# Order of TensorE's instructions within a period of a spiking delta-rule recurrence

### What does this kernel compute?

```python
h = silu(causal_conv(rms(x)))                       # (B, T, 128), T = 2048
q, k, v = heads(h @ Wq), heads(h @ Wk), heads(h @ Wv)   # 8 heads x 64; q, k normalised
drive = heads(h @ Wspike)
alpha_base = heads(silu(h @ Wau + bau) @ Wad + bad)
beta_base = h @ Wbeta + bbeta                       # the token part of beta

def step(carry, ins):
    s, mem = carry
    qt, kt, vt, dt, at, bt = ins
    mem = 0.9 * mem + dt
    spike = (mem > 0.5)                             # hard value, forward
    mem = mem - spike * 0.5
    alpha = sigmoid(at + asp * spike)
    beta = sigmoid(bt[..., None] + sum(spike * bsp, -1))   # token part + spike part
    active = any(spike);  alpha = where(active, alpha, 1);  beta = beta * active
    s = s * alpha[..., None]
    s = s + (beta * kt)[..., None] * (vt - kt @ s)[:, :, None, :]
    return (s, mem), qt @ s
```

### Which lines change?

Beta's token part becomes the first contribution to its PSUM bank and waits for the bank's previous reader; the spike part becomes the last and waits for the spikes. In TensorE's period loop, the full-array products (beta's halves, the k and v projections, the drive's projection, the square sums) change places with tile products. The second half of the v projection moves to the start of the next period, before `elements(p + 1, 2)`. ScalarE's eviction of v moves to behind the eviction of the w matrices. No product is added or removed.

```diff
--- before.py
+++ after.py
@@ -1020,18 +1020,19 @@
                     elif u in (4, 5):
 
                         if u == 4:
-                            pe.wait_ge(q["au_ready"], g + 1)
                             pe.wait_ge(q["spikes"], 2 * g + 2)
                         for m in share(u, 4, 2, M):
-                            pe.matmul(slot(bank(CHAIN), m), bsp_blocks[:, m, :], slot(spk[:], m), start=(m == 0),
-                                      stop=False, skip_group_check=True)
+                            ins = pe.matmul(slot(bank(CHAIN), m), bsp_blocks[:, m, :], slot(spk[:], m), start=False,
+                                            stop=(m == M - 1), skip_group_check=True)
+                        if u == 5:
+                            ins.then_inc(q["beta_mm"], 1)
                     elif u in (6, 7):
+                        if u == 6:
+                            pe.wait_ge(q["au_ready"], g + 1)
                         for m in share(u, 6, 2, M):
-                            ins = pe.matmul(slot(bank(CHAIN), m),
-                                            wbeta_rep[:, 2 * m:2 * m + 2, :].rearrange("p h d -> p (h d)"), x,
-                                            start=False, stop=(m == M - 1), skip_group_check=True)
-                        if u == 7:
-                            ins.then_inc(q["beta_mm"], 1)
+                            pe.matmul(slot(bank(CHAIN), m),
+                                      wbeta_rep[:, 2 * m:2 * m + 2, :].rearrange("p h d -> p (h d)"), x,
+                                      start=(m == 0), stop=False, skip_group_check=True)
                     elif u in (8, 9):
                         if u == 8:
                             pe.wait_ge(q["spikes"], 2 * g + 2)
@@ -1096,6 +1097,7 @@
                 pe.wait_ge(q["cleared"], 2)
                 for p in range(FIRST_PERIOD, LAST_PERIOD):
                     run(matrices, p - 1, 23)
+                    run(fronts, p + 1, 27)
                     run(elements, p + 1, 2)
                     run(state, p - 2, 30)
                     run(output, p - 2, 0)
@@ -1103,13 +1105,13 @@
                     run(state, p - 1, 0)
                     run(output, p - 2, 1)
                     run(matrices, p, 1)
+                    run(elements, p + 1, 6)
                     run(matrices, p, 2)
                     run(state, p - 1, 2)
+                    run(elements, p + 1, 7)
                     run(matrices, p, 3)
                     run(elements, p + 1, 4)
                     run(elements, p + 1, 5)
-                    run(elements, p + 1, 6)
-                    run(elements, p + 1, 7)
                     run(state, p - 1, 4)
                     run(matrices, p, 4)
                     run(elements, p + 1, 8)
@@ -1131,30 +1133,31 @@
                     run(output, p - 2, 16)
                     run(state, p - 1, 12)
                     run(output, p - 2, 18)
-                    run(fronts, p + 2, 14)
                     run(state, p - 1, 14)
                     run(matrices, p, 11)
+                    run(fronts, p + 2, 14)
                     run(matrices, p, 12)
                     run(output, p - 2, 19)
                     run(state, p - 1, 16)
                     run(output, p - 2, 20)
+                    if not gives(p - 2):
+                        run(fronts, p + 2, 23)
                     run(fronts, p + 2, 16)
                     run(state, p - 1, 18)
                     run(output, p - 2, 21)
                     run(matrices, p, 10)
-                    run(fronts, p + 2, 23)
+                    if gives(p - 2):
+                        run(fronts, p + 2, 23)
                     run(fronts, p + 2, 24)
                     run(fronts, p + 2, 17)
                     run(state, p - 1, 20)
-                    run(fronts, p + 2, 26)
                     run(matrices, p, 14)
                     run(matrices, p, 33)
                     run(fronts, p + 2, 28)
                     run(state, p - 1, 22)
+                    run(matrices, p, 15)
                     run(fronts, p + 2, 29)
                     run(matrices, p, 34)
-                    run(matrices, p, 15)
-                    run(fronts, p + 2, 27)
                     run(fronts, p + 2, 30)
                     run(state, p - 1, 24)
                     run(matrices, p, 18)
@@ -1163,6 +1166,7 @@
                     run(state, p - 1, 26)
                     run(matrices, p, 20)
                     run(matrices, p, 21)
+                    run(fronts, p + 2, 26)
                     run(state, p - 1, 28)
                     run(matrices, p, 22)
 
@@ -1381,10 +1385,10 @@
                     run(matrices, p - 1, 20)
                     run(state, p - 2, 26)
                     run(matrices, p - 1, 9)
-                    run(fronts, p + 1, 28)
                     run(fronts, p + 1, 31)
                     run(state, p - 2, 30)
                     run(matrices, p - 1, 24)
+                    run(fronts, p + 1, 28)
                     run(state, p - 1, 2)
                     run(fronts, p + 2, 1)
                     run(output, p - 2, 3)
```

### What does the profiler show before the change?

How to read it: one execution, slowest core, us unless ns; L and a number is a source line. 1 busy time by engine, 2 the same in 40 slices (tenths; PEclk the granted TensorE clock), 3 DMA queues, 4 the chain that set the end, 5 groups by cost and what they waited for, 6 DMA issues and landing times. The chain is left out here.

```text
span 1472.6 us, 58309 instructions; the slowest of 8 cores (1457.8 to 1472.6 us)
## 1 busy us (share of the span) xinstructions
PE 1176.2 (80%) x24870; PEld 873.6 (59%) x24870; DVE 1142.7 (78%) x2979; ACT 867.5 (59%) x1817; POOL 712.4 (48%) x686
## 2 busy tenths in 40 slices
PE   4246888888888889987875798998778888898885
PEld 2135666666676677766642466666556666665663
DVE  5888988999899998854234888897878888898761
ACT  5345555555566666563233477777667776776662
POOL 1436666666667676765111444443434444453420
PEclk9566787777889888998757899999999999999995
DMA  4000000000000000000032011131131131121010
GB/s 120 1 1 3 3 4 4 4 3 4 4 4 4 4 4 5 4 4 4 3 104 81 12 31 30 31 106 30 29 106 30 31 106 31 58 79 30 16 43 9
DMA packets 23379, 43.43 MB, mean 29 GB/s; under 512 B 4849, under 2 KB 15537, under 8 KB 22354
## 3 DMA queue, kind: packets, MB, share of 16 engines
q1 hardware_dynamic: 23122, 39.71, 9.1%
HBM read 22.27 MB, written 0.26 MB: 15 GB/s over the span
## 5 line engine op out<-in xcount | busy, mean ns | idle before, releaser
L2095 PE MATMUL ps<-layer_wqkv,xs 128*128 128x512 f32 x392 | 189.9, 615 | 20.1 <-DVE k_parts L2380 5.9
L1494 DVE TENSOR_TENSOR_SCAN ps<-small_consts,ps 128x64 f32<-128x64 f32 x512 | 150.1, 293 | 22.8 <-DVE rc_resets L1448 0.9
L634 POOL TENSOR_TENSOR rc_state_decayed<-rc_state,rc_p 128x256 f32<-128x256 f32 x128 | 91.9, 718 | 94.1 <-DVE rc_state L1509 92.8
L2079 POOL TENSOR_TENSOR pr<-pr,rs 128x1024 f32<-128x1024 f32 x32 | 60.9, 1902 | 133.0 <-DVE rs L2442 133.0
L2095 PEld LDWEIGHTS ps<-layer_wqkv,xs 128*128 128x128 f32 x392 | 71.6, 197 | 84.7 <-issue 83.8
L1481 DVE TENSOR_TENSOR ps<-rc_thresholds,ps 128x60 f32<-128x60 f32 x512 | 113.1, 221 | 10.5
L2291 ACT ACTIVATE pt<-ps 64x512 f32<-64x512 f32 x128 | 75.5, 590 | 60.9 <-PE ps L2160 58.6
L2052 POOL COPY xs<-xa 64x160 f32<-64x160 f32 x33 | 15.8, 478 | 175.8 <-PE ps L2095 107.1
L2073 POOL TENSOR_TENSOR kr<-kr,k_parts 128x1024 f32<-128x1024 f32 x33 | 77.7, 2355 | 41.7 <-DVE k_parts L2380 41.2
L2147 PE MATMUL ps<-kt,qt 64*32 64x64 f32 x4096 | 67.2, 222 | 32.1 <-ACT kt L2269 27.0
L2244 ACT ACTIVATE squares<-ps 128x1024 f32<-128x1024 f32 x65 | 66.6, 1024 | 43.9 <-PE ps L2095 43.0
(11 more groups left out here) (319 smaller groups left out, 3455.9 us busy)
## 6 DMA issues: line engine op xcount, KB each, us to landing
vs<-vs SPq DMA_DIRECT2D x33, 384.0 KB, 3.5
layer_wqkv<-in_wqkv SPq DMA_DIRECT2D x6, 1536.0 KB, 8.7
vs<-vs SPq DMA_DIRECT2D x32, 128.0 KB, 3.4
layer_wo_pairs<-in_wo SPq DMA_DIRECT2D x6, 512.0 KB, 8.8
layer_w<-in_w SPq DMA_DIRECT2D x6, 341.0 KB, 7.0
layer_w<-in_w SPq DMA_DIRECT2D x6, 192.0 KB, 6.2
x_stream<-in_x SPq DMA_DIRECT2D x4, 256.0 KB, 8.0
gate_wff<-in_L_attn_Wff SPq DMA_DIRECT2D x3, 256.0 KB, 3.2
```

Source lines behind the costliest of these rows:

```text
L634: return pool.tensor_tensor(out, x, y, ALU.mult)
L1494: dve.tensor_tensor_scan(links[:, to:to + SCAN], s.ratios, links[:, link(k):link(k) + SCAN], 0.0, ALU.mult, ALU.add).then_inc(q["resets"], 1)
L2095: ins = pe.matmul(ps[:, bank0 + m, :], xs[:, j % 2, HALO:HALO + TILE], wqkv[:, l % 2, col + 512 * m:col + 512 * m + 512], start=True, stop ...
```

### What were the times without the change?

| | |
|---|---|
| time, median of 3 runs | 1554.54 us (1491.75 to 1554.56) |
| profiled execution | 1474.43 us |
| its span, slowest core | 1472.6 us (cores 1457.8 to 1472.6) |
| mean granted TensorE clock of the cores | 0.865 to 0.881 |
| PE / DVE / ACT / POOL busy | 80% / 78% / 59% / 48% |

### Faster or slower?

The edit cost 2.9% of the run time.

| | before | after |
|---|---|---|
| time, median | 1524.62 us (4 runs, 1491.75 to 1554.56) | 1529.22 us (4 runs, 1522.56 to 1568.32) |
| ratio after / before | | **1.0289**, 95% interval 1.0219 to 1.0360 |
| profiled span, slowest core | 1472.6 us | 1520.9 us |
| mean granted TensorE clock of the cores | 0.865 to 0.881 | 0.846 to 0.860 |

The kernel became slower by 2.9%. The ratio leaves out executions in which the cores of one die had a lower clock (0.78 to 0.80 in one run of the changed kernel); the two medians mix them in, which is why they lie so close.

The account below looks back on a forecast made before the run. VectorE, 90% busy, was taken as nearest to a bound in the recurrence, TensorE right behind. Spreading's 15 us less v's 6 us gave 10 us less than the middle of 1474 and 1492: 1475 us, range 1443 to 1545 us.

Parts of the forecast that it names:

- the cap on any win: In the recurrence, VectorE's waits for TensorE, 48.9 us between 200 and 700 us, limit any gain to some 60 us.
- a quarter of 60 us: In the recurrence, the share of VectorE's waits for TensorE that spreading was expected to win back, about 15 us.
- The order of beta's parts: In beta's products, putting the token part ahead wins next to nothing by itself; waiting for spikes cost only 1.0 us.
- Spreading lifts the clock: In TensorE's recurrence, spreading full-array products lifts the granted clock and shortens bursts ahead of state steps, winning about 15 us.
- Half of v ahead of the gate product: Half of the v projection lengthens VectorE's wait by 0.7 us at nine of some thirteen periods, about 6 us.
- The output product must also wait for the later eviction of v: In the output periods, the output product waits for v's later eviction; no size was given.
- The other side: In the recurrence, a lower granted clock makes TensorE the bound, adding about 30 us, to 1510 us; over 2% slower: 0.1.

### Why was the prediction wrong?

The main cause: the change put four bursts of full-array products ahead of products for which VectorE, already busy 90% of the period, or GpSimd had to wait. The two halves of the v projection at the turn of the period (ahead of the last state step and of the gate product, the first product of alpha's token part), with v's eviction moved too but nothing else, made the kernel 1.41% slower (0.83 to 1.99%). Beta's two token halves ahead of the cross products (those of the k rows between chunks), alone, made it 1.06% slower (0.37 to 1.74%). With both put back the kernel ran at 0.9930 (0.9861 to 0.9999) of the time before. The whole change ran at 1.0289.

There was little to win on the other side. In the kernel before, the last 60 us of the recurrence are its run-out (start:end, length, then busy time and instructions of TensorE, its weight loads, VectorE, ScalarE and GpSimd), and VectorE waits there for the two products of a state step (total us, times, longest):

```profile
640.00:700.00 60.00, 48.44 (x1839) 38.69 (x1824) 24.40 (x67) 25.11 (x70) 33.17 (x40) 0.86 0.02 4
```

```profile
DVE rc_ux L1503 <- PE ps L845: 16.9, 10, 3.2
DVE rc_state L1509 <- PE ps L854: 14.6, 10, 3.4
```

- *VectorE bounds the recurrence, TensorE is close behind, and what VectorE waits for, 48.9 us between 200 and 700 us, is the cap on any win.* VectorE is the busiest engine, as said, but the cap was misread. 31.5 of the 48.9 us lie behind 640 us, as above. In the seven full periods from 183 to 440 us these waits are 5.4 us of the 24.9 us in which VectorE is idle. So there was hardly a wait that a new order could take away, and a quarter of 60 us was not to be had. In the other direction the waits have no such cap: in the changed kernel they were 22.3 us over the same seven periods.
- *The order of beta's parts is worth next to nothing by itself.* Right: with the token part first, in the old place, the kernel ran at 0.9967 (0.9913 to 1.0020).
- *Spreading lifts the clock and shortens the bursts ahead of state steps, and wins 15 us.* This is the step that failed, with its sign. Where the new order puts each burst was not worked out. The two v halves left a stretch in which the state chain had slack and went to where it had none, and the token halves went from behind the cross products to ahead of them. The granted clock fell, from a median of 0.81 over the eight cores to 0.735 between 190 and 440 us. At the turn of the period it was at half speed (1.2 of 2.4 GHz) in most periods before as well (45 of 56 over the eight cores, 53 of 56 after), but the last fall of a period came a median of 32.9 us behind the gate product before and 28.1 us after, so that more of the state chain ran at half speed. With v put back in the changed kernel it came at 33.7 us; with v's move alone at 31.7 us, so v's move brings the early fall only together with the other moves. With v computed a second time in its old places the clock was back at 0.81 and the kernel was 2.07% slower instead of 2.89%.
- *Half of v ahead of the gate product costs 6 us.* The mechanism was right, and the term was too small: the wait grew by 7.1 us over seven periods alone, and it was there in every one of them. It was priced from the mean of a product over all stretches (173 ns each, 0.7 us for four), but at the turn the clock is at half speed and the four take 1.22 us. With only this half moved the kernel was 1.05% slower (0.09 to 2.01%), about 16 us.
- *Missed: the other half of v, ahead of the last state step.* It brought 7.4 us of waiting over seven periods; with the second half of v moved alone that wait stayed at 1.4 us, with both at 7.0 us.
- *Missed: the token halves ahead of the cross products, and an engine that slows another without a wait.* The token halves delay the cross products, these delay GpSimd from 5.3 to 7.6 us behind the turn, and VectorE's operations on SBUF then run beside GpSimd's: one of them went from 0.19 to 0.78 us, VectorE's busy time from 231.85 to 238.50 us over seven periods. With two of GpSimd's operations moved ahead of the one that waits, VectorE's busy time was 232.43 us again, but the kernel's 1.0075 can't be told from the 1.0106 with the collision, as VectorE then waited for the state products behind the token halves. What of beta's cost would be left if both were taken away at once was not tried.
- *The output product must also wait for the later eviction of v.* It had no price. The last five periods, with those that give outputs, lost 12.0 us as a median of the eight cores, less per period than the seven before them (23.7 us), so no extra cost shows there.
- *The other side: the new mix lowers the clock, 30 us.* The size of the loss was near (2.9% of the 1482 us of the kernel before is 43 us), the reason only in part: about 0.8% is the clock, or more if the redundant products cost something themselves, and the rest is the place.

Two sums are slightly off, without effect: 1483 less 10 us is 1473 and not 1475, and 35.7 against 31.4 ns is 14% and not 15%.

The Trainium skill, page "TensorE: Matmul & The Clock Gate", Part 1, has it that the throttled state is the default and that activity releases it. The traces agree in direction: taking v's full-array products out of a stretch went with a lower median clock from 190 to 440 us (0.79 with that move alone, 0.735 in the whole change, 0.81 before), and redundant ones there brought it back to 0.81. Its page "SBUF — State Buffer", section "SBUF: two separate sides", describes one pair of ports shared by VectorE and GpSimd, which one instruction holds to its end. The traces agree: the operation that took 0.78 us ended 0.11 us behind the GpSimd operation that was running when it started. VectorE's scans on PSUM kept their 293 ns in both kernels.

### What carries over to other kernels?

Before products are moved in an in-order queue, mark for each place what stands behind it and who waits for that. Here a burst was free where the consumer had other work, and cost up to its length, at the clock of that stretch, where it hadn't: both v halves took 2.44 us at the turn and made a period 1.8 us longer. Count as slack only the waits of the stretch that repeats: most of those counted here lay in the last period. Price a move from the rows of the stretch into which the work goes, not from a mean over the kernel, and count the consumers' busy time as well as their waits. When a re-ordering has several moves, undo each alone: here the v halves and beta's token halves made the whole loss, and the other moves were free.

### What did the runs show of the hardware that was not expected?

- The granted clock fell towards the end of most periods and rose again some 4 to 12 us behind its turn, so groups of four full-array products of one shape took 0.71 us in the middle of a period and 1.22 us at its turn. TensorE was not idle before the clock fell at 296.09 us on core 6 of the changed kernel: from 288 us it had been working through tile and full-array products, with waits of 0.3 to 1.1 us between them.
- Redundant work paid in part: eight more full-array products per period brought TensorE's busy time over seven periods from 242.4 to 232.9 us (medians of the eight cores) and the kernel from 1.0289 to 1.0207 of the time before.
- VectorE operations with both inputs in SBUF were held to the end of a GpSimd operation that was running: with beta's change alone, all 28 operations on `rc_aus` and `rc_bounds` that took over 0.5 us in seven periods of core 0 ended 0.10 to 0.14 us behind the end of the GpSimd operation beside them (140 such on the eight cores before, 222 with beta's change). The same operations took 0.19 to 0.28 us where no GpSimd operation was running. The time shows as busy and not as a wait.
